# Reordering the units of work inside the layer body of a six-layer local-attention kernel

**Profiler page.** The page is one execution under the profiler, slowest core; times in us unless marked ns, Lnnn a source line. Parts: engine busy times, 40 slices in busy tenths (PEclk is TensorE's granted clock), DMA queues, the critical chain, the costliest instruction groups (busy, mean ns, idle before and its releaser), DMA issues. The chain is left out here.

```text
span 2016.2 us, 84904 instructions
## 1 busy us (share of the span) xinstructions
PE 1812.5 (90%) x33945; PEld 1442.4 (72%) x33945; DVE 1696.1 (84%) x3046; ACT 1320.1 (65%) x2564; POOL 1112.0 (55%) x1424
## 2 busy tenths in 40 slices
PE   4888873388999999999999999999999999999985
PEld 3555552267887788887888878888788887888874
DVE  6888885577898889899898989889998989898863
ACT  3676761255767676767677776767677677767662
POOL 3000000574758576767667685767766677757640
PEclk8687785698999999999999999999999999999997
DMA  2000000110101110111101021110111010110100
GB/s 70 11 20 29 22 34 19 56 55 21 37 18 38 62 49 18 37 37 60 49 18 37 18 79 30 37 36 19 45 64 37 18 37 19 48 39 28 37 20 22
DMA packets 27876, 72.25 MB, mean 36 GB/s; under 512 B 7155, under 2 KB 12702, under 8 KB 27038
## 3 DMA queue, kind: packets, MB, share of 16 engines
q1 hardware_dynamic: 25726, 70.29, 11.7%
q10 hardware_dynamic: 2080, 1.05, 0.2%
HBM read 21.22 MB, written 5.37 MB: 13 GB/s over the span
## 5 line engine op out<-in xcount | busy, mean ns | idle before, releaser
L876 POOL TENSOR_TENSOR part<-cs 128x256 f32<-128x256 f32 x384 | 281.0, 732 | 416.5 <-DVE cs L1142 416.5
L1142 DVE TENSOR_TENSOR cs<-rawb,rots 128x1024 f32<-128x1024 f32 x384 | 461.5, 1219 | 51.9 <-ACT sq L940 44.7
L885 POOL TENSOR_TENSOR part<-part,nrm 128x512 f32<-128x512 f32 x384 | 396.3, 1058 | 43.7 <-DVE nrm L106 43.7
L877 POOL TENSOR_TENSOR part<-cs 128x256 f32<-128x256 f32 x384 | 281.7, 734 | 0.0
L940 ACT ACTIVATE sq<-rawb 128x512 f32<-128x512 f32 x384 | 231.9, 604 | 73.6 <-PE rawb L1304 71.7
L1148 DVE TENSOR_REDUCE nrm<-sq 128x16 f32<-128x1024 f32 x192 | 232.0, 1208 | 0.0
L1328 PE MATMUL wide<-idf,part 128*128 128x128 f32 x1536 | 224.9, 274 | 5.1 <-ACT qT L949 4.3
L961 ACT ACTIVATE pr<-pr 128x512 f32<-128x512 f32 x192 | 121.7, 634 | 150.4 <-DVE pr L1169 150.2
L1328 PEld LDWEIGHTS wide<-idf,part 128*128 128x128 f32 x1536 | 181.5, 141 | 50.4 <-issue 17.5
L1302 PE MATMUL rawb<-wh,xh 128*128 128x512 f32 x384 | 195.1, 508 | 21.7 <-POOL wl L867 12.8
L1373 PEld LDWEIGHTS wide<-V,pT 64*32 64x32 f32 x12288 | 138.2, 106 | 68.6 <-issue 68.6
(11 more groups left out here) (209 smaller groups left out, 3951.0 us busy)
## 6 DMA issues: line engine op xcount, KB each, us to landing
V<-V SPq DMA_DIRECT2D x96, 390.0 KB, 4.0
stage<-w_qkv_dram SPq DMA_DIRECT2D x6, 1536.0 KB, 8.7
V<-V SPq DMA_DIRECT2D x48, 130.0 KB, 3.5
scratch<-g_osb SPq DMA_DIRECT2D x8, 512.0 KB, 2.6
wo<-w_o_dram SPq DMA_DIRECT2D x6, 512.0 KB, 9.3
w<-w_dram SPq DMA_DIRECT2D x6, 384.0 KB, 3.1
w<-w_dram SPq DMA_DIRECT2D x6, 192.0 KB, 2.9
g_oc<-scratch SPq DMA_DIRECT2D x32, 32.0 KB
```

The source lines that it names most:

```text
L876: nc.gpsimd.tensor_tensor(dst[:, :, 0, :], c[:, :, 0, :], s[:, :, 1, :], ALU.add)
L877: nc.gpsimd.tensor_tensor(dst[:, :, 1, :], c[:, :, 1, :], s[:, :, 0, :], ALU.add).then_inc(added, 1)
L885: nc.gpsimd.tensor_tensor(p3, p3, nrm[:, 2, UH * u:UH * u + UH].unsqueeze(2).to_broadcast([P, UH, HD]), ALU.mult).then_inc(scaled, 1)
L1142: nc.vector.tensor_tensor(dst, src, tab, ALU.mult).then_inc(turned, 1)
```

**Starting point.**

- time before, median of 3 (lowest, highest): 2010.91 us (2005.38, 2016.72)
- the profiled execution: time, span: 2018.03 us, 2016.2 us
- busy, share of the span: TensorE, VectorE, ScalarE, GpSimd: 90%, 84%, 65%, 55%
- TensorE busy, 1000 to 1100 us: 99.15 us of 100, granted clock 1.00
- TensorE busy, 1600 to 1700 us (a layer boundary in it): 96.68 us of 100, granted clock 1.00
- VectorE, ScalarE, GpSimd busy, 1000 to 1100 us: 89.17, 70.12, 67.74 us
- GpSimd waiting for VectorE's rotation (L876), 500 to 1900 us: 369.3 us
- ScalarE waiting for centering before Exp (L961), 500 to 1900 us: 125.4 us
- TensorE waiting for the normed tokens (L1427), 500 to 1900 us: 12.1 us, 17 times

**Computes.**

```python
def local_attention(q, k, v):            # 16 heads of 64, windows of 32 queries over 64 keys
    sim = jnp.einsum('bhwie,bhwje->bhwij', bq, bk2) * QK_SCALE
    sim = jnp.where(mask, -jnp.finfo(sim.dtype).max, sim)
    attn = jax.nn.softmax(sim, -1)
    return jnp.einsum('bhwij,bhwje->bhwie', attn, bv2).reshape(b, h, n, d)

def attn_layer(x, Wqkv, qs, ksc, Wo):
    q, k, v = jnp.split(x @ Wqkv, 3, -1)
    ...
    q = l2norm(q) * qs
    k = l2norm(k) * ksc
    q = q * cos * scale + rotate_half(q) * sin * scale
    k = k * cos * inv + rotate_half(k) * sin * inv
    return local_attention(q, k, v) ... @ Wo

def ffn_layer(x, g, bln, W1, b1, W2, b2):
    xn = (x - mu) / jnp.sqrt(var + 1e-05) * g + bln
    a, gate = jnp.split(xn @ W1 + b1, 2, -1)
    return a * jax.nn.gelu(gate, approximate=False) @ W2 + b2

for i in range(DEPTH):                   # 6
    x = attn_layer(shift_tokens(x), ...) + x
    x = ffn_layer(shift_tokens(x), ...) + x
```

**Modification.** Only the order of units inside a body changes, on all four engines, and one wait of TensorE ahead of the loop is dropped. GpSimd: seven `apply_norms` ahead of the additions; the pieces of `split_low` are spread, and piece 2 moves from the last body of a layer to the first body of the next. ScalarE: `align` right after the diagonals, the transposes' copies earlier, `split_high` of the following layer spread over the body, `square(7)` ahead of the copy of the values. VectorE: `sum_squares` earlier, `add_ffn` ahead of `rotate(5)`, `center(0)` after `gate(2)`. TensorE: `hidden(0)` and `hidden(1)` together, `raw(4)` and `raw(5)` together, one more transpose ahead of the scores, `means` after the transposes of the probabilities.

```diff
--- before.py
+++ after.py
@@ -901,28 +901,34 @@
                     apply_norms(n-1, 1, F)
                     apply_norms(n-1, 2, F)
                     apply_norms(n-1, 3, F)
-                if F:
-                    add_turned(n, 0)
-                    add_turned(n, 1)
-                if A:
                     apply_norms(n-1, 4, F)
                     apply_norms(n-1, 5, F)
                     apply_norms(n-1, 6, F)
                 if F:
+                    add_turned(n, 0)
+                    add_turned(n, 1)
+                if A:
+                    apply_norms(n-1, 7, F)
+                if later:
+                    split_low(first, 2)
+                if F:
                     add_turned(n, 2)
-                if A:
-                    apply_norms(n-1, 7, F)
-                if F:
                     add_turned(n, 3)
+                if later:
+                    split_low(first, 3)
+                if F:
                     add_turned(n, 4)
                 if later:
-                    for k in range(3, WPARTS):
-                        split_low(first, k)
+                    split_low(first, 4)
                 if following is not None:
-                    for k in range(3):
-                        split_low(following, k)
+                    split_low(following, 0)
                 if F:
                     add_turned(n, 5)
+                if later:
+                    split_low(first, 5)
+                if following is not None:
+                    split_low(following, 1)
+                if F:
                     add_turned(n, 6)
                     add_turned(n, 7)
 
@@ -1039,16 +1045,18 @@
                     copy_values(a, 3)
                 if E:
                     diagonals(r, n)
+                if C:
+                    align(t, bt)
                 if F:
                     square(n, 0)
                     square(n, 1)
+                if following is not None:
+                    split_high(following, 0)
                 if A:
                     copy_qk(a, 0)
+                    copy_qk(a, 1)
                 if E:
                     gelu(r, 0)
-                if A:
-                    copy_qk(a, 1)
-                if E:
                     gelu(r, 1)
                 if F:
                     square(n, 2)
@@ -1057,25 +1065,28 @@
                     copy_qk(a, 3)
                 if F:
                     square(n, 3)
+                if following is not None:
+                    split_high(following, 1)
                 if E:
                     gelu(r, 2)
-                if C:
-                    align(t, bt)
+                if A:
+                    copy_qk(a, 4)
                 if later:
                     split_high(first, 3)
                 if A:
                     probs(a, 0)
-                    copy_qk(a, 4)
                     copy_qk(a, 5)
                 if F:
                     square(n, 4)
                 if A:
+                    copy_qk(a, 6)
+                    copy_pT(a, 0)
                     probs(a, 1)
-                    copy_pT(a, 0)
-                    copy_qk(a, 6)
                     copy_qk(a, 7)
                 if F:
                     square(n, 5)
+                if following is not None:
+                    split_high(following, 2)
                 if A:
                     copy_pT(a, 1)
                 if C:
@@ -1084,9 +1095,6 @@
                 if later:
                     split_high(first, 4)
                     split_high(first, 5)
-                if following is not None:
-                    for k in range(3):
-                        split_high(following, k)
                 if A:
                     probs(a, 2)
                     copy_pT(a, 2)
@@ -1096,8 +1104,8 @@
                     probs(a, 3)
                     copy_pT(a, 3)
                 if F:
+                    square(n, 7)
                     copy_values(n, 0)
-                    square(n, 7)
                     copy_values(n, 1)
 
             walk_layers(act, step)
@@ -1216,30 +1224,27 @@
                 if F:
                     rotate(n, 0)
                     rotate(n, 1)
+                    sum_squares(n, 0)
                 if E:
                     gate(r, 0)
-                if F:
-                    sum_squares(n, 0)
-                if E:
                     gate(r, 1)
                 if F:
                     rotate(n, 2)
                     rotate(n, 3)
-                if A:
-                    center(a, 0)
                 if E:
                     gate(r, 2)
                 if A:
+                    center(a, 0)
                     center(a, 1)
                 if F:
+                    sum_squares(n, 2)
                     rotate(n, 4)
-                    sum_squares(n, 2)
-                    rotate(n, 5)
-                if A:
-                    take_o(a, 0)
                 if E:
                     add_ffn(r, br)
-                if A:
+                if F:
+                    rotate(n, 5)
+                if A:
+                    take_o(a, 0)
                     center(a, 2)
                     take_o(a, 1)
                     center(a, 3)
@@ -1459,45 +1464,42 @@
                     transpose_qk(a, 1, C)
                 if E:
                     hidden(r, 0, C)
+                    hidden(r, 1, C)
+                if F:
+                    raw(n, l, 2)
                 if A:
                     transpose_qk(a, 2, C)
-                if E:
-                    hidden(r, 1, C)
-                if F:
-                    raw(n, l, 2)
+                if F:
+                    raw(n, l, 3)
                 if A:
                     transpose_qk(a, 3, C)
-                if F:
-                    raw(n, l, 3)
+                    transpose_qk(a, 4, C)
                 if E:
                     hidden(r, 2, C)
                 if A:
                     scores(a, 0)
+                    transpose_qk(a, 5, C)
                 if F:
                     raw(n, l, 4)
-                if A:
-                    transpose_qk(a, 4, C)
-                if C:
-                    means(t, E)
-                if A:
-                    transpose_qk(a, 5, C)
-                if F:
                     raw(n, l, 5)
                 if A:
                     transpose_qk(a, 6, C)
                     transpose_probs(a, 0)
                     transpose_qk(a, 7, C)
-                    transpose_probs(a, 1)
                 if E:
                     ffn_out(r)
+                if A:
+                    transpose_probs(a, 1)
+                if C:
+                    means(t, E)
                 if A:
                     weigh_values(a, 0)
                     scores(a, 1)
                     weigh_values(a, 1)
+                if F:
+                    raw(n, l, 6)
                 if C:
                     variances(t, E)
-                if F:
-                    raw(n, l, 6)
                 if A:
                     transpose_probs(a, 2)
                 if F:
@@ -1512,7 +1514,6 @@
                 if F:
                     values(n, l, 1)
 
-            pe.wait_ge(wmask_ready, 1)
             walk(pe, top, step)
 
             def center_tokens(b):
```

More of the change, by code:

```diff
@@ L903, in step @@
                     apply_norms(n-1, 3, F)
+                    apply_norms(n-1, 4, F)
+                    apply_norms(n-1, 5, F)
+                    apply_norms(n-1, 6, F)
                 if F:
@@ L907, in step @@
                 if A:
-                    apply_norms(n-1, 4, F)
-                    apply_norms(n-1, 5, F)
-                    apply_norms(n-1, 6, F)
+                    apply_norms(n-1, 7, F)
+                if later:
+                    split_low(first, 2)
                 if F:
                     add_turned(n, 2)
-                if A:
-                    apply_norms(n-1, 7, F)
+                    add_turned(n, 3)
+                if later:
+                    split_low(first, 3)
                 if F:
-                    add_turned(n, 3)
                     add_turned(n, 4)
                 if later:
-                    for k in range(3, WPARTS):
-                        split_low(first, k)
+                    split_low(first, 4)
                 if following is not None:
-                    for k in range(3):
-                        split_low(following, k)
+                    split_low(following, 0)
                 if F:
                     add_turned(n, 5)
+                if later:
[3 more added lines that the diff above has]
+                if F:
                     add_turned(n, 6)
@@ L1232, in step @@
                 if A:
+                    center(a, 0)
                     center(a, 1)
                 if F:
+                    sum_squares(n, 2)
                     rotate(n, 4)
-                    sum_squares(n, 2)
+                if E:
+                    add_ffn(r, br)
+                if F:
                     rotate(n, 5)
```

(11 more changed lines are left out.)

**After the run.** New time over old: 1.0101, so slower.

| | before | changed |
|---|---|---|
| time, median (lowest, highest) | 2012.91 us (2005.38, 2016.72), 4 runs | 2034.83 us (2031.91, 2038.09), 4 runs |
| ratio to before, 95% interval | | 1.0101 (1.0076 to 1.0126) |
| span of the profiled execution | 2016.2 us | 2034.3 us |
| first to last output projection, in the trace | 1540.8 us | 1558.2 us |
| plain bodies (30 of them): mean; what they are | 32.17 us; 20 of 31.93 to 32.00, 10 of 32.55 to 32.61 | 32.54 us; all 32.51 to 32.58 |

The changed kernel is slower by 1.0%. A body is counted from one output projection on TensorE to the next; plain ones are those of layers 2 to 6 that aren't the first or last of a layer, without the fill and the drain. Of the 17.4 us that the stretch of all bodies grew, the plain ones make 30 x 0.37 = 11.2 us and the last bodies of the layers about 5.

What follows compares the result with a forecast made beforehand. TensorE was taken as the bound; 2.5 to 7.5 us more at five layer boundaries and 48 x (-0.15 to 0.1) us in the bodies gave about +2 us: 2013 us, 8 in 10 between 1985 and 2038.

Steps and rivals of the forecast that it cites:

- TensorE bounds the part, and time moves only with its remaining gaps: Steady bodies, 32.0 us between output projections: TensorE has almost no idle time, so only its remaining gaps move the time.
- The first half of a body: plus or minus 0.2 us, near zero in sum: Third hidden product and scores about 0.4 us later, ScalarE's centering wait perhaps 0.5 us longer; plus or minus 0.2 us.
- The earlier square(7) gives VectorE 0.2 us that is not on TensorE's path: ScalarE's square(7) moved earlier: VectorE gains 0.2 us, which is not on TensorE's path.
- Aligned copies earlier: With paired work, spares TensorE small first-half waits, 0.4 us a body, ending near 1992 us; faster had chance 0.34.
- The last body of a layer: high splits leave a 2.64 us gap and cost up to 1 us in busy stretches; the first body: 0.5 us: Five layer boundaries: moved high splits stall up to 1 us each; next body's raw(4) may wait 0.5 us for split_low(2).
- The gaps after raw(6) stay, for the change keeps that order: Probs transpose after the last raw product: about 0.27 us lost, expected to stay since scores, centering, Exp, copy keep order.

**Why the prediction held in its range but missed in its sum.**

The forecast was 2013 us with 1985 to 2038 us as the range, about 2 us more than before; measured were 2034.8 us, a ratio of 1.0101 (1.0076 to 1.0126).

The range reached 25 us and more to either side, while the terms of the sum, 2.5 to 7.5 us at the layer boundaries and -7.2 to 4.8 us in the bodies, reach only from -4.7 to 12.3 us. The measured 21.9 us lie outside of them, and so do the 17.4 us that the trace shows in the layers. The range held because it was wide, not because its terms did.

**Main cause.** A body is TensorE's work from one output projection to the next; the plain ones, not first or last of a layer, make 11 of the 17 us by which the layers grew. Their mean went from 32.17 to 32.54 us because the first scores start later: 12.09 us into a body instead of 11.15 in the two thirds of the bodies before that nothing held up. Of these 0.94 us the transposes moved ahead of the scores are 0.43 us, which is saved behind them; the rest is lost. Two paths, both made late by moves on ScalarE, lead to that start, and the later one sets it.

The one that sets it in the changed kernel is ScalarE's row. The aligned copies (0.83 us) went ahead of the squares, into ScalarE's densest stretch, so that a copy comes late that empties a PSUM bank. q and k are transposed in eight units that take two banks in turn: those of unit 4, which the change had moved ahead of the scores, wait for the copy of unit 2. The scores start at 12.09 to 12.10 us in every plain body, whenever the products before them began.

The other is hidden behind it. square(7) went ahead of a copy, so VectorE ended the roots of the norms earlier and GpSimd began its row of norm products earlier (3.07 to 3.28 us into a plain body instead of 3.36 to 3.56). The VectorE op that makes the normed tokens xn, from SBUF to SBUF, then came too late for the boundary between GpSimd's second and third product, and took 0.94 to 1.15 us instead of 0.41 as in two thirds of the bodies before. TensorE's first hidden product, which needs xn, started at 6.41 to 6.62 instead of 6.16 us of a body. That the swap does this was shown in the kernel before; no run put square(7) back in the changed one.

With xn read from PSUM, free of GpSimd, the changed kernel's plain bodies still took 32.53 us (32.54 as changed); with the aligned copies put back alone 32.46 us, now longer or shorter with xn; with both 32.24 us, and the ratio to before fell to 1.0024 (1.0001 to 1.0046). With the splits of the weights put back as well it was 0.9996 (0.9970 to 1.0021). These three edits make up for the loss, but they do not account for all of it: reading xn from PSUM is a gain and not a move taken back, and about 0.3 us of a plain body stays open (below).

**"TensorE bounds the part, and time moves only with its remaining gaps."** That held. Plain bodies went from a mean of 32.17 to 32.54 us with the same products, and the parts that were found show as waits on TensorE's timeline.

**"The first half of a body: plus or minus 0.2 us, near zero in sum."** This step failed. It was made up from one body of the trace in which xn took 0.41 us, and it put down 0 for an op whose length had two values in the same trace (0.41 and 1.25 us); the table of the page before had TensorE waiting for these tokens 17 times, 12.1 us in all. The sum then used even less than 0.2 us, from -0.15 to 0.1 us a body. The plain bodies lost 0.37 us on the mean and 0.57 us against the undisturbed ones. The forecast had the scores 0.4 us later, for the transposes ahead of them, and they came 0.94 us later; it looked for the loss before Exp, whose wait grew by only 0.24 us (0.59 to 0.83), and the losses lay at the first hidden product and at the transposes of unit 4.

**"The earlier square(7) gives VectorE 0.2 us that is not on TensorE's path."** This failed in the kernel before: made alone there, the swap gave a long xn in 44 of 48 bodies (17 before) and brought the plain bodies from a mean of 32.17 to 32.37 us; the ratio of the times, 1.0017 (0.9991 to 1.0042), is too near to 1 to show it. A gain off the critical path moved the start of another engine's row. In the changed kernel itself taking the late xn away gave only 0.01 us a body, since ScalarE's row was later still.

**"Aligned copies earlier" counted as a possible gain only.** 0.83 us of ScalarE's work was moved from ahead of Exp, where it had waited 0.59 us for centering even with these copies in the row, to a place where TensorE soon waits for it. In the kernel with xn from PSUM, where that wait stands open, it is 0.37 us in a plain body.

**"The last body of a layer: high splits leave a 2.64 us gap and cost up to 1 us in busy stretches; the first body: 0.5 us."** The mechanism was right for the last bodies, which grew by 1.2 us, from 32.3 to 33.5. They took 33.5 us whether xn took 0.41 or 1.30 us; in one where it took 0.41 us the transposes of unit 4 waited 0.84 us behind one more split on ScalarE. With the splits put back alone they took 32.8 us, so 0.7 us of it is the splits. For the first bodies the term was wrong: they took 34.5 us with the splits moved and 34.5 us with them put back, so low split 2 behind the norm products cost nothing. It ended 12.6 to 12.7 us after the roots, as forecast (12.5), but the fifth set of raw products, which needs it, starts 15.7 to 16.1 us into the body with the splits moved or put back. Only where the aligned copies were back and xn came from PSUM did it wait for the split, 0.3 to 0.8 us, and there too the body took no longer than with the splits put back (34.0 to 34.1 us both). In all, putting the splits back took 4.0 us off the bodies (1558.2 to 1554.2 us), within the 2.5 to 7.5 us forecast; the ratio of the times went from 1.0101 to 1.0047, which is 11 us, more than the trace accounts for.

**"The gaps after raw(6) stay, for the change keeps that order."** Held: the transposes of the probabilities behind the second scores still wait for Exp, 0.18 us by the changed kernel's trace, and start 3.77 us after the start of those scores in both kernels, though the small products of the variances now stand between.

**What stays open.** With both waits undone the plain bodies take 32.24 us, and the undisturbed ones of the kernel before 31.96. The timeline shows 0.22 us of wait at the transposes of unit 4, for ScalarE's copy of unit 2. That TensorE's new order is behind it is likely and not shown: no run moved only these transposes back, and put back together with their copy on ScalarE, but with the aligned copies left early, they met other waits (32.48 us with xn from PSUM, 32.84 us without). Why the latter was worse than the changed kernel itself was not settled. The new orders on VectorE and GpSimd were not put back in any run, apart from the low splits.

**What to carry to other kernels.**

Where engines run fixed rows side by side, undo two suspects together as well as one by one: when two paths meet and come nearly equally late, the later one sets the time, so taking either away moves next to nothing (0.01 and 0.08 us of a body here) and both together give 0.30 us. The spread tells which one binds: here xn's delay varied by 0.2 us from body to body while the bodies stayed equal, so xn did not bind. A remedy that the kernel before lacked as well does not show that a loss is explained, even when it brings the time back. Before a move is called free since its engine has slack, look at what the earlier end releases, and whether some later op has two lengths in the trace; a single body is too small a sample for that. Put moved work into the idle time in front of a wait of its own engine, and check each unit that another engine takes next: 0.5 to 0.8 us of work ahead of one copy was enough to make the bound engine wait.

**What the runs showed of the hardware.**

A VectorE op from SBUF to SBUF (xn: tensor_scalar, 128x256, f32) took 0.41 us at its shortest, but beside GpSimd's products, one started every 1.00 us, it was seen with up to 1.30 us, and the wait stands inside its recorded length. In the plain bodies it ended 3.2 us after the start of GpSimd's first product whenever it had started 1.93 us or more after it, though the second product runs until 2.05 us. A difference of 0.05 us in its start (1.88 against 1.93 us) made one of 0.8 us in its length. Where it got in first, GpSimd's next product was the longer one, 1.12 to 1.19 instead of 1.04 us. Read from PSUM it took 0.54 or 0.55 us in all 48 bodies, slower than at its best from SBUF, but with no wait. With the norm products delayed by a GpSimd op of 0.42 us it went back to 0.43 us in the median with no edit on VectorE.

The Trainium skill says, in "SBUF — State Buffer", section "SBUF: two separate sides", that VectorE and GpSimd share one pair of ports as an exclusive lock, held for the whole instruction by whichever starts first, and that a VectorE op in a two-port mode needs the pair. The trace agrees: the long xn ends 0.15 us after one of GpSimd's 1.04 us products does, and a short one lengthens the product behind it. In "VectorE: DVE Perf Modes", section "What auto-detection actually checks", it says that the two-port mode is taken when a single source and the destination are both in SBUF and their outer dimensions are both even or equal; the steady 0.54 us of xn with its source in PSUM, against 0.41 us at best from SBUF, agrees with that.
